# A graph-attention and FFN kernel: waits, flag copies and transposes of the dense pass put in another order

### Which function is being tuned?

```python
def reference(x, src, dst, Wq, bq, Wk, bk, Wv, bv, Wo, bo, wr, br, w1, b1, w2, b2):
    h = layernorm(x)
    q, k, v = (h @ Wq + bq) * scaling, h @ Wk + bk, h @ Wv + bv       # 8 heads of 32
    s = einsum('ehd,ehd->eh', q[src], k[dst])
    attn = segment_softmax(s, src)
    x = x + segment_sum(attn * v[dst], src) @ Wo + bo
    u = layernorm(x)
    weights = u @ wr + br
    sel = the 24,999 rows with the largest weights
    y = (gelu(u[sel] @ w1 + b1) @ w2 + b2) * weights[sel]
    return x + (u, with y added to the chosen rows)
```

### What was edited?

Four things are changed in the dense pass.

TensorE: a product waits, before tiles 0, 2 and 4 of its group, for the copy of its own transposed bank; until now tile 0 waited for all three. The transposes of group j+1 stand behind the products of tiles 2, 3 and 4 of group j; until now they stood behind tiles 1, 2 and 3. The flags (`has_t`) are transposed a group further ahead, into four buffers in place of two.

ScalarE: in a slot the sum of group j-1 comes ahead of the first copy of transposes; until now it stood between the first and the second. `d_sum` no longer waits itself for the store of two groups ago.

VectorE: the parts of `d_first` and `d_gain` are interleaved, so that they share their drains. The means of group j+2 come behind the gain of group j-1; until now they came ahead of it. The gain is signalled before the dot products are done, and these have a semaphore of their own, on which the store waits. `d_second` waits for the old store ahead of its statistics.

```diff
-        has_t = early(BR, 2, P, dt=bf16, each=2)
+        has_t = early(BR, 4, P, dt=bf16, each=2)
...
             def store_u(j, u, tail=False):
                 sp.wait_ge(d_u, j + 1)
+                sp.wait_ge(d_dot, j + 1)
...
-            def d_turned(j, u, c, n=G, done=0):
-                act.wait_ge(d_tp, j * 3 + (c + 1 - done))
...
+            def d_turned(j, q, u, c, n=G):
+                act.wait_ge(d_tp, j * 3 + (c + 1))
+                k = min(2 * c + 2, n)
+                last_ = act.activation(ht[:, u, 2 * c:k, :].rearrange("p k d -> p (k d)"),
+                                       turn_ps[c][:, 0:(k - 2 * c) * D], ACT.Copy)
+                if c == 2:
+                    last_ = act.activation(has_t[:, (q + 1) % 4, :], sort_ps[0][0:BR, D:D + P], ACT.Copy)
                 last_.then_inc(d_ht, 1)
...
                 act.wait_ge(d_gs, j + 1)
-                act.wait_ge(d_ust[u], jj * 32 + 16)
...
                 if not first:
                     d_dev1(j - 1, 1 - u)
-                d_turned(j + 1, 1 - u, 0, nxt)
                 if ahead:
                     d_dev(j + 2, u, ahead)
                 if not first:
-                    d_sum(j - 1, i * 2 + (q - 1) // 2, 1 - u)
+                    d_sum(j - 1, 1 - u)
+                d_turned(j + 1, (q + 1) % 4, 1 - u, 0, nxt)
                 if nxt == G:
-                    d_turned(j + 1, 1 - u, 1, nxt)
-                d_turned(j + 1, 1 - u, 2, nxt, done=int(nxt != G))
+                    d_turned(j + 1, (q + 1) % 4, 1 - u, 1)
+                    d_turned(j + 1, (q + 1) % 4, 1 - u, 2)
...
-            def d_proj(j, u, k, s, first=False, flags=3):
-                if k == 0:
-                    pe.wait_ge(d_ht, j * 3 + flags)
+            def d_proj(j, q, u, k, s, first=False):
+                if k % 2 == 0:
+                    pe.wait_ge(d_ht, j * 3 + (k // 2 + 1))
...
                 for k in range(G):
-                    d_proj(j, u, k, (q * G + k) % 4, first=first and k < 4)
-                    if k in (1, 2, 3) and (nxt == G or k != 2):
-                        d_turn(j + 1, 1 - u, k - 1, nxt)
+                    d_proj(j, q, u, k, (q * G + k) % 4, first=first and k < 4)
+                    if k >= 2 and (nxt == G or k == 2):
+                        d_turn(j + 1, 1 - u, k - 2, nxt)
...
             def d_second(jj, u, n=G):
+                dve.wait_ge(d_ust[u], jj * 32 + 16)
                 for k in range(n):
                     dve.bn_stats(st_b[:, k, :], x1[:, u, k, 0:D])
-                dve.wait_ge(d_ust[u], jj * 32 + 16)
-                dve.sem_inc(aside, 1)
                 dve.drain()
...
                 if ahead:
-                    d_first(j + 2, i + (q + 2) // 4, (q + 2) % 4, u, ahead)
+                    d_stats(j + 2, *nxt, ahead)
                 if not first:
-                    d_gain(j - 1, (q + 3) % 4, 1 - u)
+                    d_inverse(j - 1, (q + 3) % 4, 1 - u)
+                if ahead:
+                    d_flags(j + 2, *nxt, u, ahead)
+                dve.drain()
+                if not first:
+                    d_gain(1 - u)
+                if ahead:
+                    d_means(u, ahead)
+                dve.drain()
+                if not first:
+                    d_dots(1 - u)
                 d_x(j, q, u, first=(isinstance(j, int) and j < 2), which=range(2))
```

More of the change, by code:

```diff
@@ L120, in gnn_ffn_kernel @@
         chosen = sb("chosen", [P, FC], i32)
-        SPACE = 37900
+        SPACE = 38080
         space = sb("space", [P, SPACE])
@@ L343, in gnn_ffn_kernel @@
         shift_off = sb("shift_off", [P, 8])
+        turn_ps = (tp_ps[0], tp_ps[1], sort_ps[0])
         up_ps = [half[0][:, :], half[1][:, :], sort_ps[0][:, :], sort_ps[1][:, :]]
@@ L391, in gnn_ffn_kernel @@
         d_gs = sem("d_gs")
+        d_dot = sem("d_dot")
+        d_flags0 = sem("d_flags0")
         d_u = sem("d_u")
@@ L798, in d_dev1, with d_sum @@
                 act.activation(sd1[:, u, 0:nt_], nt[:, u, 0:nt_, 1], ACT.Sqrt, bias=eps[:, 0:1]).then_inc(d_sd1, 1)
-            def d_sum(j, jj, u, nt_=G):
+            def d_sum(j, u, nt_=G):
                 act.wait_ge(d_gs, j + 1)
-                act.wait_ge(d_ust[u], jj * 32 + 16)
                 for k in range(nt_):
@@ L826, in _ @@
                 d_norm(u, u, u)
+            act.wait_ge(d_flags0, 1)
+            act.activation(has_t[:, 0, :], half[3][0:BR, 0:P], ACT.Copy)
             for c in range(3):
-                d_turned(0, 0, c)
+                d_turned(0, 0, 0, c)
             for q in range(4):
@@ L838, in _ @@
             d_dev1(NGRP - 1, 1)
-            d_sum(NGRP - 1, NGRP // 2 - 1, 1)
+            d_sum(NGRP - 1, 1)
             d_dev1(NGRP, 0, 1)
-            d_sum(NGRP, NGRP // 2, 0, 1)
+            d_sum(NGRP, 0, 1)
             act.wait_ge(order_ready, 1)
@@ L1028, in _ @@
             pe.matmul(hist, nothing[0:EP, 0:P], nothing[0:EP, 0:TH], start=False, stop=True).then_inc(hist_done, 1)
-            turn_ps = (tp_ps[0], tp_ps[1], sort_ps[0])
             def d_turn(j, u, c, n=G, first=False):
@@ L1042, in d_turn @@
                 if c == 2:
-                    last_ = pe.matmul(turn_ps[2][:, D:D + P], has_all[:, ds(j * BR, P)], ident_h[:, :],
+                    last_ = pe.matmul(turn_ps[2][:, D:D + P], has_all[:, ds((j + 1) * BR, P)], ident_h[:, :],
                                       start=True, stop=True)
                 last_.then_inc(d_tp, 1)
-            def d_proj(j, u, k, s, first=False, flags=3):
-                if k == 0:
-                    pe.wait_ge(d_ht, j * 3 + flags)
+            def d_proj(j, q, u, k, s, first=False):
+                if k % 2 == 0:
+                    pe.wait_ge(d_ht, j * 3 + (k // 2 + 1))
                 if not first:
@@ L1054, in d_proj @@
                     pe.matmul(ps, ht[:, u, k, c * P:(c + 1) * P], wvoe[:, c, :], start=(c == 0), stop=False)
-                pe.matmul(ps, has_t[:, u, :], bias_d[:, k, :], start=False, stop=True).then_inc(d_mm, 1)
+                pe.matmul(ps, has_t[:, q, :], bias_d[:, k, :], start=False, stop=True).then_inc(d_mm, 1)
             def d_slot(i, q, nxt=G, first=False):
@@ L1071, in _ @@
             pe.wait_ge(has_ready, 1)
+            pe.matmul(half[3][:, 0:P], has_all[:, 0:P], ident_h[:, :], start=True, stop=True)\
+              .then_inc(d_flags0, 1)
             for c in range(3):
@@ L1097, in _ @@
             d_slot(LOOPS, 1, nxt=1)
-            d_proj(NGRP, 0, 0, (2 * G) % 4, flags=2)
+            d_proj(NGRP, 2, 0, 0, (2 * G) % 4)
             pe.wait_ge(order_ready, 1)
@@ L1547, in _ @@
             dve.drain()
-            def d_first(j, jj, q, u, n=G):
+            def d_stats(j, jj, q, n=G):
                 dve.wait_ge(d_in[q], jj * 16 + 16)
@@ L1553, in d_first @@
                     dve.bn_stats(st_a[:, k, :], xg[:, q, k, 0:D])
+            def d_flags(j, jj, q, u, n=G):
                 dve.tensor_copy(gate[:, q, :, 0:n], gate_n[:, :, ds(j * G, n)])
                 dve.wait_ge(d_hst[u], (j // 2 if isinstance(j, int) else jj * 2 + q // 2) * 16 + 16)
-                dve.sem_inc(aside, 1)
-                dve.drain()
+                dve.tensor_copy(hx[:, u, 0:n, 259], cnt_n[:, ds(j * G, n)])
+            def d_means(u, n=G):
                 for k in range(n):
@@ L1560, in d_first @@
                 last_.then_inc(d_var, 1)
-                dve.tensor_copy(hx[:, u, 0:n, 259], cnt_n[:, ds(j * G, n)])
             def d_scale(j, q, u, n=G):
@@ L1588, in d_second @@
                 last_.then_inc(d_var1, 1)
-            def d_gain(j, q, u, n=G):
+            def d_inverse(j, q, u, n=G):
                 dve.wait_ge(d_sd1, j + 1)
@@ L1593, in d_gain @@
                 dve.tensor_tensor(dot[:, u, 0:n], x1[:, u, 0:n, D + 1], sdk[:, q, 0:n], ALU.mult)
-                dve.drain()
+            def d_gain(u, n=G):
                 dve.tensor_scalar(gain[:, u, 0:n], nt[:, u, 0:n, 2], 1.0, None, ALU.add)
                 dve.scalar_tensor_tensor(shift[:, u, 0:n], nt[:, u, 0:n, 0], -1.0, nt[:, u, 0:n, 2],
-                                         ALU.mult, ALU.mult)
+                                         ALU.mult, ALU.mult).then_inc(d_gs, 1)
                 dve.tensor_tensor(dot[:, u, 0:n], dot[:, u, 0:n], x1[:, u, 0:n, D], ALU.add)
-                dve.drain()
-                dve.tensor_tensor(nt[:, u, 0:n, 3], dot[:, u, 0:n], nt[:, u, 0:n, 2], ALU.mult).then_inc(d_gs, 1)
+            def d_dots(u, n=G):
+                dve.tensor_tensor(nt[:, u, 0:n, 3], dot[:, u, 0:n], nt[:, u, 0:n, 2], ALU.mult).then_inc(d_dot, 1)
             def d_slot(i, q, first=False, ahead=G):
@@ L1604, in d_slot @@
                 u = q % 2
+                nxt = (i + (q + 2) // 4, (q + 2) % 4)
                 if ahead:
-                    d_first(j + 2, i + (q + 2) // 4, (q + 2) % 4, u, ahead)
+                    d_stats(j + 2, *nxt, ahead)
                 if not first:
-                    d_gain(j - 1, (q + 3) % 4, 1 - u)
```

(19 more changed lines are left out.)

### What did one profiled run look like?

The page is one execution under the profiler, slowest core; times in us unless marked ns, Lnnn a source line. Parts: engine busy times, 40 slices in busy tenths (PEclk is TensorE's granted clock), DMA queues, the critical chain, the costliest instruction groups (busy, mean ns, idle before and its releaser), DMA issues.

```text
span 3308.0 us, 54330 instructions
## 1 busy us (share of the span) xinstructions
PE 2564.9 (78%) x14686; PEld 1597.2 (48%) x14686; DVE 2278.5 (69%) x7222; ACT 1649.5 (50%) x3051; POOL 1686.9 (51%) x1929
## 2 busy tenths in 40 slices
PE   0588388686877558888888884119999999999998
PEld 0122266464655424444444442016766677666676
DVE  7999798888888637777777774555555555555554
ACT  0000288585785536666666663005455544555443
POOL 2677472373750146666566564025555555555553
PEclk9766699797897879999999997559999999999999
DMA  2100176474664411111111100001111111111111
GB/s 61 33 1 1 62 238 239 151 240 162 219 236 166 150 37 44 47 45 51 48 42 50 48 27 23 19 13 41 49 50 48 50 48 48 49 48 48 49 46 39
DMA packets 155519, 253.78 MB, mean 77 GB/s; under 512 B 59392, under 2 KB 112196, under 8 KB 155466
## 3 DMA queue, kind: packets, MB, share of 16 engines
q1 hardware_dynamic: 87208, 158.45, 13.9%
q0 software_dynamic: 63840, 91.29, 10.3%
q10 hardware_dynamic: 4418, 3.42, 0.4%
HBM read 113.60 MB, written 162.11 MB: 83 GB/s over the span
## 4 chain that ended last, share of the span: by engine, by line
PE 61%; DVE 13%; issue 10%; ACT 9%; DVEq 3%; POOL 2%; POOLq 0%; DMA 0%; ACTq 0%; SPq 0%
PE half L1227 23%; PE half L1128 12%; PE sort_ps L1227 8%; PE half L1054 5%; ACT space L804 3%; PE sort_ps L1026 2%; PE sort_ps L1145 2%; PE half L1130 2%; ACT space L857 2%; DVE space L1505 2%; DVE space L1582 1%; PE sort_ps L1143 1%; ACT space L779 1%; DVE space L1553 1%; PE tp_ps L1236 1%
## 5 line engine op out<-in xcount | busy, mean ns | idle before, releaser
L589 POOL DMA_INDIRECT list<-pay_blk,idx_blk x440 | 474.4, 1078 | 191.9 <-issue 96.7
L1128 PE MATMUL half<-wqkv_s,space 128*128 128x512 f16 (+1 forms) x1956 | 450.4, 370 | 144.5 <-ACT space L857 143.4
L1054 PE MATMUL half<-wvoe,space 128*128 128x258 f32 x1564 | 453.2, 417 | 129.2 <-ACT space L793 94.3
L1227 PE MATMUL half<-w2s,space 128*128 128x256 f16 x4704 | 536.7, 273 | 0.0
L1227 PEld LDWEIGHTS half<-w2s,space 128*128 128x128 f16 x4704 | 460.3, 98 | 62.4
L1054 PEld LDWEIGHTS half<-wvoe,space 128*128 128x128 f32 x1564 | 289.5, 206 | 205.6 <-issue 81.5
L1128 PEld LDWEIGHTS half<-wqkv_s,space 128*128 128x128 f16 x1956 | 180.7, 101 | 338.7 <-issue 208.4
L704 POOL DMA_INDIRECT out<-space x196 | 195.8, 999 | 225.3 <-DVE space L2155 180.5
L864 ACT ACTIVATE space<-half 128x512 f32<-128x512 f32 x324 | 170.2, 526 | 247.0 <-PE half L1128 241.8
L967 ACT ACTIVATE space<-half,b1s 128x512 f16<-128x512 f32 x196 | 134.8, 688 | 299.0 <-PE half L1227 291.1
L631 POOL DMA_INDIRECT space<-hx_t,space x224 | 233.9, 1044 | 94.3 <-issue 94.3
(11 more groups left out here) (493 smaller groups left out, 4957.6 us busy)
## 6 DMA issues: line engine op xcount, KB each, us to landing
hx_t<-space SPq DMA_DIRECT2D x78, 650.0 KB
space<-in_x SPq DMA_DIRECT2D x78, 640.0 KB
out<-space SPq DMA_DIRECT2D x78, 640.0 KB
list<-pay_blk,idx_blk POOLq DMA_INDIRECT x440
out<-space POOLq DMA_INDIRECT x308, 2.4
space<-hx_t,space POOLq DMA_INDIRECT x224
space<-out,space POOLq DMA_INDIRECT x196, 2.8
space<-norm_t,space POOLq DMA_INDIRECT x196, 2.4
```

The source lines that it names most:

```text
L589: pool.indirect_dma_start(lists[k % 2], IDX(ap=idx_blk[0:n, u, c:c + 1], axis=0), pay_blk[0:n, u, c:c + 1], None, bounds_check=list_end, o ...
L1054: pe.matmul(ps, ht[:, u, k, c * P:(c + 1) * P], wvoe[:, c, :], start=(c == 0), stop=False)
L1128: last_ = pe.matmul(ps, lhs(p, c), wqkv_s[:, q, c, a:b], start=(k == 0), stop=(k == len(steps) - 1))
L1227: last_ = pe.matmul(ps, lhs(a), rhs(b), start=(n == 0), stop=(n == len(steps) - 1))
```

### How long did it take before?

| | |
|---|---|
| median of 3 runs | 3307.17 us (3305.04 to 3309.69) |
| the profiled execution | 3309.77 us |
| its span | 3308.0 us |
| TensorE matmul busy in the span | 2564.9 us (78%) |
| VectorE busy | 2278.5 us (69%) |
| ScalarE busy | 1649.5 us (50%) |
| granted TensorE clock, mean | 0.893 of full speed |
| first and last product of the dense pass (L1054) begin at | 386.9 us and 1131.4 us |

### Did it help?

The edit saved 0.85% of the run time.

The changed kernel takes 3277.2 us (median of 4 runs, 3276.32 to 3279.28), against 3306.11 us for the kernel before (4 runs, 3301.0 to 3309.69). The ratio is 0.9915, with a 95% interval of 0.9897 to 0.9932. The profiled execution took 3276.32 us, with a span of 3274.6 us.

What follows compares the result with a forecast made beforehand. The prediction took VectorE to bound the dense pass, the only part changed. Less waiting (-30 us), fewer drains (-8) and the ring through ScalarE (+14) summed to -24 us, giving 3283 us, range 3250 to 3316.

Steps and rivals of the forecast that it cites:

- VectorE bounds the pass, and its waiting is what can be won: Dense pass: VectorE is busy 72.5 of 80 us; it waits 43.6 us for products and 6.4 us for square roots.
- 30 us of the 50 us: Dense pass: of VectorE's 50 us of waiting for products and ScalarE's square roots, 30 us were taken as gone.
- the ring: ScalarE's square root waits for means, these for the reciprocal, this for ScalarE: about 8.4 us a turn, charged 14 us.
- The waits by bank make tile 0's product start earlier: TensorE: tile 0's product, held 1.99 us by its group's last copy, starts earlier with waits by bank and early flags.
- One drain less is 8 us: Dense pass: one drain less for each group, perhaps 0.1 us by estimate, saves 8 us over 78 groups.
- The prediction's worst case: ScalarE becomes the limit at 8.8 us a turn, 0.4 us more per group, about 3320 us; slower by over 0.2%: 0.19.
- The sum of -24 us: Whole kernel: -30 for waiting, -8 for drains, +14 for the ring, giving 3283 us; faster by over 0.2%: 0.67.

### Why was the prediction right, and what it had wrong?

The prediction said 3283 us with a range of 3250 to 3316; the kernel took 3277.2 us, down from 3306.1. The main cause of the gain is the pair of changes on TensorE: each product waits for its own bank of copies (which needs the flags a group ahead), and the transposes of the next group stand behind the products of tiles 2, 3 and 4. Put alone into the kernel before, this pair gave 3266.8 us, ratio 0.9882 (0.9858 to 0.9905), with VectorE's waiting for products down from 43.6 to 6.5 us. The new orders on ScalarE and VectorE brought nothing on top; the changed kernel is about 10 us slower than the pair alone. The runs of the two kernels do not overlap (3276.3 to 3279.3 against 3264.8 to 3267.2 us), the intervals of their ratios do by a little (0.9897 to 0.9932 against 0.9858 to 0.9905).

**VectorE bounds the pass, and its waiting is what can be won: right.** The prediction took 30 us of the 50 us that VectorE waited for products and square roots. Its waiting for products fell from 43.6 to 8.8 us, that is by 34.8 us. The waiting for the square root that the prediction counted fell from 6.4 to 3.0 us, but the waiting for the other one, in the ring below, rose from 0.7 to 5.7 us, of which 2.5 us come before the last full group. About 12 us came back as short waits for the input (5.5 us) and ahead of the second statistics (6.3 us). In all, VectorE's idle time between the first statistics and those of the last full group fell by 30.4 us, from 105.8 to 75.5 us, and this stretch became 33 us shorter.

**The waits by bank make tile 0's product start earlier, and that brings the 30 us: incomplete.** This step failed as it was put. With the waits by bank and the early flags alone in the kernel before, tile 0's product did start earlier, and the kernel took 3306.9 us, no gain at all. TensorE works in order: it then stood at the next group's first transposes until ScalarE had normalised that group, 114.8 us in the pass where it had been 11.6 us. Only with the transposes one tile later is there a third product to do in that time. The prediction never priced the place of the transposes, although it was in the diff. Both are needed in the changed kernel: waiting for all three copies again gave 3322.6 us, and the transposes at their old place gave 3296.3 us, against 3277.2 us. The later place alone, in the kernel before, was not run.

**What was not in the sum: TensorE's clock.** The prediction counted waits. But in the kernel before, a wait of TensorE of 1.99 us for the last copy was followed by a granted clock of 0.50, half of full speed, and the next product took 2.08 us in place of 1.03 to 1.14 us. Of 73 comparable slots (one slot is VectorE's work for one group) 33 had a lowered clock, with a mean of 8.88 us against 8.32 us for the others; after the change only 5 had. By that count 17 of 28 us lie in slots with a lowered clock and 11 us are shorter slots at full clock. The clocks of 0.50 and 1.00 are the two levels that the Trainium skill gives in "TensorE: Matmul & The Clock Gate", Part 1, 1.2 and 2.4 GHz; this trace agrees, with granted clocks of 0.50 and 1.00 and product times of about 2 to 1 (2.08 against 1.03 to 1.14 us). The same showed with the waits by bank alone, where a wait of 2.49 us was followed by a product of 1.93 us and 21 slots had a mean of 9.58 us. This share is bookkeeping from the traces, and a rough one: no run held the clock fixed, and slots with a lowered clock also hold the longer waits. With the transposes at their old place TensorE's waits for copies and for the normalisation were 1.4 us at most, the clock stayed up in 66 of 73 slots, and two thirds of the gain was still lost, so the clock is not the whole of it.

**One drain less is 8 us: not shown.** VectorE's old order, with a drain more in each slot, was faster in the changed kernel (3267.1 us) and not slower, but it also undid the ring below, so it says nothing of the drain alone. With ScalarE's old order, the new order on VectorE gave 3262.1 us against 3266.8 us for the pair alone; that is 5 us, the intervals overlap (0.9844 to 0.9892 and 0.9858 to 0.9905), and the two kernels differ in more than the drain.

**The ring through ScalarE costs 14 us: right in mechanism, and about right in size.** ScalarE's square root for group j+2 waits for the means, these stand on VectorE behind the reciprocal of group j-1, and that waits for ScalarE's other square root. The prediction put one turn of it at 8.4 us, 7.1 us of work and 1.3 us of waiting. In the changed kernel's trace a turn took 8.15 us, with ScalarE idle for 1.36 us in it, and in 59 of 76 slots VectorE's reciprocal began within 0.06 us after the end of that square root; with ScalarE's old order it did so in 5 of 76, with VectorE's in 4. The prediction's worst case, a turn of 8.8 us and a time of 3320 us, did not occur: the slots at full clock took 8.17 us. The ring needs both new orders:

| with both changes on TensorE | ScalarE old | ScalarE new |
|---|---|---|
| VectorE old | 3266.8 us | 3267.1 us |
| VectorE new | 3262.1 us | 3277.2 us |

Undoing either order opens it. ScalarE's old order puts the first copy of transposes, 0.6 us, into the idle time, and is worth 15 us: its interval of 0.9844 to 0.9892 lies below the changed kernel's of 0.9897 to 0.9932. The copy also comes earlier by it, and TensorE's 76.6 us of waiting for that copy are gone (67.1 us for the normalisation stand in their place); how much of the 15 us that is, no run shows. VectorE's old order leaves the copy where it is and is worth 10 us; there the intervals overlap by a little (0.9879 to 0.9907), and the mean slot at full clock has the same direction, 8.03 us against 8.17. The kernel in the upper right cell kept the early signal of the gain and the earlier wait of the second statistics, which the upper left one does not have.

The sum of -24 us was near the measured -29 us partly by luck. The prediction gave 30 us to the waits by bank, which alone brought nothing; with the later transposes, which it did not price, and with the clock, which it left out, they brought 37 us (3304.1 to 3266.8). For the orders on VectorE and ScalarE it had -8 + 14 = 6 us on the other side; the runs have about 10 us.

### What carries over to other kernels?

When an early start is bought on an in-order engine, look at the next instruction of its queue: here the wait moved from the products (94.3 us) to the transposes behind them (from 11.6 to 114.8 us), and paid only once another product stood ahead of that. When two engines hand work to each other twice in a slot, don't place every step behind the other engine's; leave work that is ready, such as a PSUM copy, in the gap of the ring. And a wait of TensorE can cost more than its length if the clock falls in it, so look at the granted clock behind a wait before pricing it.

### What did the runs show of the hardware?

I had not expected waits this short to be followed by a lower clock between two dense stretches of matmuls: after TensorE waits of 1.99 us (kernel before) and 2.49 us (waits by bank alone) the granted clock went to 0.50, and in the first case it was back at 1.00 no later than 3.6 us after work had begun again. It was not so each time: of 27 waits of 1.86 to 2.12 us for the last copy in the kernel before, 16 were followed by a clock below 1.00 in the next 3 us, and 11 were not. In the kernels whose repeated waits for copies or for the normalisation stayed at 1.1 to 1.4 us, 5 to 7 of 73 slots had a lowered clock; in the changed kernel and with the old place of the transposes all of these lie at the start of the pass or in the two slots behind a ranking stretch. In the kernel before, 14 of the slots were over 9.4 us long, and in the one where tile 0 waited for all copies (waits of up to 2.3 us) 27.
